# Attention with a deformable convolution: the last quarter of samples of a step taken at the last key tile

## The edit

The part (2,3) leaves its place behind the offset convolution. EXP_PARTS has 12 key tiles in place of 11: (2,3) stands at key tile 31, the last one, ahead of the projection, and seven of the others move forward by one to three key tiles. In the step behind the last one, which has no exps, it follows (2,2) directly. `parts_at` finds the part of a key tile by its place in EXP_PARTS, and needs no edit.

```diff
-EXP_PARTS = (1, 4, 7, 10, 13, 16, 19, 22, 25, 28, 31)
+EXP_PARTS = (1, 4, 6, 9, 12, 14, 17, 20, 23, 25, 28, 31)
@@ ScalarE, the step without exps
                         for part in range(PARTS):
-                            if t < 2 or t == 2 and part < PARTS - 1:
+                            if t < 3:
                                 sample_part(s - 1, t, part)
...
-                if 2 in sample:
-                    sample_part(s - 1, 2, PARTS - 1)
```

## The program it belongs to

```python
# layer 0
xn = group_norm(x, norm_w, norm_b)
q, k, v = split(einsum('bchw,oc->bohw', xn, qkv_w) + qkv_b)          # 4 heads of 32 channels
attn = softmax(einsum('bhqd,bhkd->bhqk', q, k) * scale)
feat_l = proj(einsum('bhqk,bhkd->bhqd', attn, v)) + x
# layer 1; feat_up is feat_s, since both are 64 x 64
offset_feat = conv2d(concatenate([feat_l, feat_up * 2]), W_off)      # 1x1
om = conv2d(offset_feat, W_om, pad=1) + b_om                         # 3x3; 8 groups x 9 taps x (y, x, mask)
# each group and tap: four neighbours of the shifted point, mixed by its fractions
val = (gather(y0, x0) * (1-ly)*(1-lx) + gather(y0, x0+1) * (1-ly)*lx
       + gather(y0+1, x0) * ly*(1-lx) + gather(y0+1, x0+1) * ly*lx) * sigmoid(mask)
out = relu(einsum('bgckhw,ogck->bohw', val, w) + b_dcn) + feat_l
```

## The kernel as it stood

| what | value |
|---|---|
| time, median of 3 runs | 12791.27 us (12788.11 to 12794.99) |
| profiled execution, its own time | 12817.39 us |
| its span | 12815.6 us |
| GpSimd busy | 10755.6 us (84%), 8192 gathers of 964 ns on average |
| GpSimd idle between instructions ("issue") | 1099.6 us, 7199 times |
| GpSimd until the first indices | 392.7 us, once |
| GpSimd waits for a sampled part | 261.4 us, 8 times; of these 113.1 us in the first 1200 us, and 44.5, 47.7 and 47.6 us, once each, at the starts of images 2, 3 and 4 |
| TensorE matmuls busy | 8976.2 us (70%), granted clock 0.817 of full speed |
| VectorE busy | 7764.9 us (61%) |
| ScalarE busy | 2914.6 us (23%) |

### Its profile

The page is one execution under the profiler, slowest core; times in us unless marked ns, Lnnn a source line. Parts: engine busy times, 40 slices in busy tenths (PEclk is TensorE's granted clock), DMA queues, the critical chain, the costliest instruction groups (busy, mean ns, idle before and its releaser), DMA issues. The chain is left out here.

```text
span 12815.6 us, 142591 instructions
## 1 busy us (share of the span) xinstructions
PE 8976.2 (70%) x42228; PEld 3218.4 (25%) x42228; DVE 7764.9 (61%) x8925; ACT 2914.6 (23%) x3357; POOL 10755.6 (84%) x24581
## 2 busy tenths in 40 slices
PE   5667777775778767777677777766677766777732
PEld 1222222222222222222222222222222222222211
DVE  3466566665656666656666656666466666656633
ACT  2222222221222221122122222212222211222200
POOL 0488888887888888888788888888788888888888
PEclk8888888876888887788778888887788888888865
DMA  3222211112111111111211111111211111111111
GB/s 93 76 66 68 75 29 25 28 29 61 29 36 25 28 29 28 29 29 30 55 35 29 29 29 26 28 29 28 62 25 34 29 28 29 29 29 25 28 23 23
DMA packets 458222, 470.26 MB, mean 37 GB/s; under 512 B 149552, under 2 KB 273840, under 8 KB 457392
## 3 DMA queue, kind: packets, MB, share of 16 engines
q0 software_dynamic: 262144, 268.96, 10.0%
q1 hardware_dynamic: 97328, 119.95, 3.6%
q10 hardware_dynamic: 97920, 71.35, 1.8%
HBM read 390.46 MB, written 69.21 MB: 36 GB/s over the span
## 5 line engine op out<-in xcount | busy, mean ns | idle before, releaser
L392 POOL DMA_INDIRECT g<-patches,idx x8192 | 7896.3, 964 | 1248.2 <-issue 1099.6
L388 POOL TENSOR_TENSOR carrier<-carrier 128x1 f32<-128x1 f32 x15872 | 2784.0, 205 | 137.1
L957 DVE TENSOR_TENSOR ring<-ring,hats 128x1024 f32<-128x1024 f32 x1024 | 1259.4, 1230 | 2581.5 <-PE ring L641 1981.3
L478 ACT ACTIVATE p<-ring 128x1024 f32<-128x1024 f32 x2048 | 2091.4, 1023 | 2836.8 <-PE ring L608 2067.4
L583 PE MATMUL ring<-k,q 128*128 128x512 bf16 x4096 | 1806.3, 540 | 1189.1 <-DVE mx L826 757.0
L826 DVE TENSOR_REDUCE mx<-ring 128x1 f32<-128x1024 f32 x2048 | 2385.1, 1218 | 308.2 <-PE ring L583 308.2
L607 PE MATMUL ring<-q,k 128*128 128x512 bf16 x4096 | 1604.5, 392 | 391.1 <-ACT p L478 126.5
L608 PE MATMUL ring<-q,k 67*128 67x512 bf16 x4096 | 1591.3, 389 | 0.0
L641 PE MATMUL ring<-fx,hats 64*128 64x512 f32 x4096 | 1206.2, 667 | 215.6 <-ACT hats L466 135.7
L959 DVE TENSOR_REDUCE dval<-ring 128x16 f32<-128x1024 f32 x1024 | 1254.0, 1225 | 35.4
L663 PE MATMUL ps_o<-p,v 128*32 128x512 f32 x8192 | 1102.8, 611 | 3.4 <-ACT p L478 3.4
(11 more groups left out here) (113 smaller groups left out, 5528.4 us busy)
## 6 DMA issues: line engine op xcount, KB each, us to landing
g<-patches,idx POOLq DMA_INDIRECT x8192
patch_in<-in_fpad ACTq DMA_DIRECT2D x544, 64.0 KB
patches<-patch_out ACTq DMA_DIRECT2D x136, 256.0 KB
k<-k_parts SPq DMA_DIRECT2D x96, 256.0 KB
q<-q_parts SPq DMA_DIRECT2D x192, 128.0 KB
k_parts<-v SPq DMA_DIRECT2D x16, 768.0 KB
q_parts<-p SPq DMA_DIRECT2D x32, 384.0 KB, 2.6
p<-in_x SPq DMA_DIRECT2D x4, 2048.0 KB
```

What stands on the lines that cost most here:

```text
L388: last = nc.gpsimd.tensor_tensor(carrier[:, col:col + 1], carrier[:, 0:1], carrier[:, 0:1], ALU.add)
L392: nc.gpsimd.indirect_dma_start(out=g[:, part, j - CUTS[part] * GROUPS, :], out_offset=None, in_=patches[b], in_offset=bass.IndirectOffsetO ...
L478: nc.scalar.activation(p[:, n % 4, :, :], ring[u % 2][:, :, :], ACT.Exp, scale=SCALE)\
L957: then(V.tensor_tensor(cells, cells, hy[:, at * HEIGHT:(at + 1) * HEIGHT].unsqueeze(2).to_broadcast([128, HEIGHT, GC]), ALU.mult))
```

## Expected

GpSimd's gathers were taken to set the time: 12791 us, plus 61 at image starts, plus 10 in ordinary steps, minus 8 in step 1, gives 12854 us, between 12808 and 12910 us.

## Timing with the edit

Run time stayed within half a per cent, up by 0.36%.

| | before | after |
|---|---|---|
| time, median | 12790.37 us (12779.9 to 12795.2, 8 runs) | 12834.24 us (12829.72 to 12842.85, 8 runs) |
| ratio after to before | | 1.0036, 95% interval 1.0025 to 1.0047 |
| span of the profiled execution | 12815.6 us | 12861.4 us |
| GpSimd's wait for a sampled part | 261.4 us, 8 times | 309.8 us, 7 times |
| at the starts of images 2, 3 and 4 | 44.5, 47.7, 47.6 us | 63.9, 66.7, 67.6 us |

The change costs 43.9 us. All the waits lie in the first 1600 us or at the three image starts, and in ordinary steps behind them GpSimd waits for no sampled part, before or after. The starts grew by 58.4 us (198.2 - 139.8), and the first 1600 us shrank by 9.9 us; the sum of all waits grew by 48.4 us, where the span grew by 45.8 us.

What follows compares the result with a forecast made beforehand.

Steps and rivals of the forecast that it cites:

- Later by 20.3 us at each image start, 61 us in all: At the three image starts, with no margin, (3,0) ending 20.3 us later adds to each GpSimd wait: 61 us.
- 23.6 us later for the projection: With (2,3) ahead of it, the projection starts near 5688.8 us and not at 5665.26 us: 23.6 us later.
- the 3.3 us of sampling that leave the stretch behind the convolution: Behind the convolution, 3.3 us go, so (3,0) ends 20.3 us later.
- the data to be used 1.9 us after GpSimd's last gather of a part: Data used 1.9 us after GpSimd's end of a part, so (2,3) is weighted at 5685.8 us.
- The margin left in an ordinary step, 3.3 us: In ordinary steps, GpSimd's margin over (3,0) falls from 23.6 to 3.3 us.
- The 10 us set aside for steps in which it fails: Ordinary steps cost nothing, or a microsecond or so where the chain runs long: 10 us in all.
- the rival on the slow side: The 3.3 us margin isn't there and 28 steps lose 4 us each: about 12960 us; no separate chance given.
- 8 us off at the beginning: In step 1, where GpSimd waits for VectorE, parts come one to three key tiles sooner: 8 us off.
- The way to the other side: TensorE's rest shortens the chain behind the last key tile, earlier parts save in step 1: about 12762 us; faster 0.08.

## Looking back

### Why the prediction was right, and where its terms were off

**The main cause.** GpSimd issues the gathers and sets the pace: 23.6 us for a part (a quarter of a tile, 16 gathers; (2,3) is the last part of tile 2), 16 parts in a step. VectorE works in order and waits for them, so its place in the step is tied to the last part that it waits for. The change makes that the part (2,3), ahead of the projection, where it was (2,2). Everything behind it is then later against the gathers: the projection, the offset convolution, at an image start also the new image's keys and values, and a quarter of the maxima, up to the part (3,0), whose buffer GpSimd needs to go on. In an ordinary step a margin of 16 to 27 us absorbed that, and 2.8 to 5.8 us of it are left. At the three image starts there is none: there the projection starts 23.3 to 23.9 us later against the gathers, and GpSimd's waits grew from 44.5, 47.7 and 47.6 us to 63.9, 66.7 and 67.6 us, 58.4 us in all. The waits of the first 1600 us shrank by 9.9 us. The time rose by 43.9 us.

**Later by 20.3 us at each image start, 61 us in all: right.** Measured: 19.4, 19.0 and 20.0 us. The prediction got it by counting GpSimd's parts on from one row to another, 23.6 us later for the projection, and taking off the 3.3 us of sampling that leave the stretch behind the convolution. From the projection to the end of (3,0) one ordinary step took 89.4 us before and 86.1 us after, which is just that. At the start of image 3 the same stretch shortened by 5.6 us, from 163.9 to 158.3 us, 2.3 us more than the term had. The projection starts 23.8 us later there and GpSimd's own parts up to the wait took 0.8 us less, which makes the 19.0 us (23.8 - 5.6 + 0.8).

The prediction took the data to be used 1.9 us after GpSimd's last gather of a part. Counted from the row in which the next part begins it was 1.5 us before (5660.74 to 5662.23 us) and 1.6 us after the change (5693.01 to 5694.59 us). The Trainium skill says in Perfetto Trace Analysis, under "DMA Instruction — SWDGE (GPSIMD)", that such an instruction's end in the profile is the end of writing the descriptors and not of moving the data. The trace agrees by that gap. In the last step of image 2, which leads into a start, the gap was 5.4 us before and 5.6 us after; a count on ordinary steps alone doesn't see that, and it cancels here.

**The margin left in an ordinary step, 3.3 us: right.** Its median over the 24 ordinary steps is 4.4 us, and no ordinary step behind the first 1600 us has a wait. **The 10 us set aside for steps in which it fails: not needed.** This was the largest error of the sum. The smallest margin left was 2.8 us. With it went the rival on the slow side, 4 us in each of 28 steps.

**8 us off at the beginning, for parts sampled earlier: right in size, in part by luck.** The waits of the first 1600 us fell by 9.9 us: four of the five shrank, by 3.3 to 5.6 us each, and one rose, from 17.7 to 23.8 us, which the term had not allowed for. With 58.4 - 9.9 = 48.5 us the terms hold the measured 43.9 us within 5 us; 2.6 us of the difference are already there between the profile's waits and its spans, and were not followed up.

**The way to the other side, a rest for TensorE that gives its time back: it didn't come.** In the maxima of 24 steps the mean granted clock was 0.69 before and 0.65 after, and these stretches took 2481 us together both times. In the ordinary step read, the chain behind the last key tile shortened by the moved part alone. At the start of image 3 it shortened by 2.3 us more, against 23.8 us of delay.

**What the prediction had not seen.** It put the whole cost on (2,3), and counted the earlier key tiles of the other parts only as a gain. With matmuls left out of the exps, the same in all, the time was 12752.06 us in the old order, 12781.15 us with the earlier key tiles and (2,3) left behind the convolution, and 12802.3 us with the whole change: 29.1 us, and 21.2 us more for moving (2,3) as well. (2,2) had stood at the last key tile, with nothing between it and the projection; at key tile 28 the work of three key tiles follows it. At the image starts the projection came 10.6 to 10.9 us later for it, and GpSimd's waits grew by 10.7 us on average. In the whole change this is hidden, since VectorE then waits for (2,3) later still. So the two costs don't add: what counts each time is how much of VectorE's work stands between its last wait for a gather and (3,0). What the move costs with the old key tiles, where the gathers set the pace, was not measured; by the counting above it would be the same 20 us at each image start.

**What holds only at this pace.** On two other chips the kernel before took 14280 and 14238 us. The exps of a step took 243 us on average there with (2,3) moved alone, where they took 194 us in the kernel before at the first pace, and GpSimd waited in ordinary steps too, 1600 us and more in all. There the move with the old key tiles cost 0.3%, and the earlier key tiles alone 3.9 to 4.1%. Why these lengthen the exps there (263 us on average against 243 us) stays open: the granted clock was lower, 0.85 to 0.89 against 0.88 to 0.91, but nothing shows which is the cause of which. The whole change was not run there.

### What to carry to other kernels

When an engine that works in order waits for the engine that sets the pace, look for its last such wait in a round, and count what stands between it and the next thing the pacing engine needs: moving a consumer earlier in its program moves that wait ahead of more work, and it speeds up nothing if nobody was waiting for that consumer. A margin that ordinary rounds have can be gone where a round carries extra work, as at the image starts here, so weigh a reorder there and not in the mean step. A cost found where one engine sets the pace is not the cost where another does; see that the kernel before runs at the same pace before an experiment is read against it.

### What the hardware showed that was not expected

The same kernel, on one core, took 12788 us on one chip and 14280 and 14238 us on two others, 11.7% apart at most. The instructions of VectorE, ScalarE and GpSimd were as long as before there (with the move alone a gather took 962 ns, against 964 ns before, and an exp 1023 ns both times). The difference lies in the exps, TensorE's densest stretch: one step's took 197 us at a granted clock of 0.97, and 248 to 257 us at 0.89 to 0.91. The maxima between them took some 103 us at either pace. The clock alone doesn't give that: scaled by 0.97 / 0.91, the 197 us would be 210 us, an estimate from these rows, and TensorE's busy time in the stretch rose by 13 us only, from 175.7 to 188.8 us. What else delays TensorE there stays open.

In ordinary steps the data of the last waited part was used 1.4 to 1.7 us after GpSimd's last gather of it, in 24 of 24 steps after the change. In the last step of images 1 to 3 it took 5.4 to 5.8 us, before and after. SyncE issues a load of 2 MB for the next image at that time (at 6037.44 us before the change, where the last gather of (2,2) started at 6038.83 us), and with (2,2) at key tile 28, ahead of that load, the gap was 1.5 us in these steps too. That the load is the cause is likely from this and was not tested.
